# Transposed softmax with split row maxima and one PSUM ring, in a four-block attention kernel

### What does this kernel compute?

```python
def _attention(q, k, v, causal):            # block S (causal) and block C
    scores = jnp.einsum('bhld,bhmd->bhlm', q, k) / np.sqrt(KD).astype(q.dtype)
    if causal:
        scores = jnp.where(mask, -jnp.inf, scores)
    probs = jax.nn.softmax(scores, axis=-1)
    return jnp.einsum('bhlm,bhmd->bhld', probs, v)
...
qh = q.reshape(Bt, H, Lt, KD)               # no transpose: a head is 16 rows of q
kh = k.reshape(Bt, H, Lt, KD)
...
scores = jnp.einsum('bhqd,bhkd->bhqk', Q, K) * scale      # block 0
attn = jax.nn.softmax(jnp.where(context_mask[:, None, None, :], scores, -jnp.inf), axis=-1)
```

### Which lines change?

In blocks 0, S and C the scores are computed twice. A first pass (S) has one row tile of 32 rows for every two heads, four of them, one PSUM bank each; VectorE only reduces it to row maxima, negated (M). The maxima are split into three bf16 parts that add up to the float32 value (X), turned by a bf16 matmul (NT) and copied to MXT. A second pass (ST) computes keys by queries, and a bf16 matmul with a selector adds the maxima inside PSUM; ScalarE takes the exponential from PSUM straight into PT. The steps E, T and the subtraction stay in block 3 alone. q and k of S and q of C are reshaped by VectorE's transpose of 32 x 32 blocks instead of through DRAM; v of S and the context's k and v still go through DRAM. The two rings of two banks become one ring of four banks for each slot. One transposing load of the small rows is replaced by a load and a TensorE transpose (shape), the layer norms' addition of epsilon moves from GpSimd to VectorE, and the orders of all steps and the merging of the two slots are new.

```diff
+RING = {
+    "shape": (1, "a"), "cT": (1, "a"), "k": (1, "a"), "v": (1, "a"), "kv1": (1, "a"), "xT": (1, "a"), "q": (1, "a"),
+    "q1": (1, "a"), "ckv": (1, "a"), "ckT": (1, "a"), "vS": (1, "a"), "NT": (1, "a"), "ST": (4, "a"), "PV": (1, "a"),
+    "ONT": (1, "a"), "f1": (1, "a"), "q3": (1, "a"), "v3": (1, "a"), "T": (1, "a"), "PV3": (1, "a"),
+    "S": (4, "d"), "S3": (2, "d"), "OTT": (1, "d"), "OUT": (1, "d"), "qk": (1, "d"), "qc": (1, "d"), "k3": (1, "d"),
+    "f2": (1, "d"), "OUT3": (1, "d"),
 }
-def units(block):
-    if block == "S":
-        return [(p, qt, half) for p in range(2) for qt, half in ((0, 0), (1, 0), (1, 1))]
-    return [(p, qt, 0) for p in range(2) for qt in range(2)]
-def last_tile(block, p):
-    return 2 * max(u for u, (pp, _, _) in enumerate(units(block)) if pp == p) + 1
+BANKS = 4
...
+        if name not in RING:
+            continue
+        n, by = RING[name]
+        at += at % 2 if n > 1 else 0
+        parts = 2 if n > 1 else 1
+        st.banks = [(at + j) % BANKS for j in range(n)]
+        for b in st.banks:
+            if b in holder:
+                other, done = holder[b]
+                st.room[other] = max(done, st.room.get(other, 0))
+        st.full, st.empty = count[by]
+        for j, b in enumerate(st.banks):
+            holder[b] = (by, st.empty + 1 + j * parts // n)
+        st.parts = parts
+        count[by][0] += parts
+        count[by][1] += parts
+        at += n
...
+        QT = [u[:, 0:4 * T].rearrange("p (t m n) -> p t m n", t=2, m=2) for u in U]
+        KT = [u[:, 4 * T:8 * T].rearrange("p (t m n) -> p t m n", t=2, m=2) for u in U]
+        KC = [u[:, 8 * T:8 * T + 4 * C].rearrange("p (t m n) -> p t m n", t=2, m=2) for u in U]
...
+                if st.name == "qk" or st.name == "qc":
+                    b = bank(st)
+                    for k, tile in enumerate((QT, KT) if st.name == "qk" else (QT,)):
+                        src = b[:, k * D:(k + 1) * D].rearrange("p (b d) -> p b d", d=HD)
+                        ins = dve.transpose(tile[s][:, i, :, :].rearrange("p m (a b) -> p b m a", b=HD),
+                                            src[:, :, None, :].to_broadcast([P, HD, 2, HD]))
+                    ins.then_inc(d_empty[s], 1)
...
+                if st.name == "M":
...
+                    n = P * (1 + qt) if blk == "S" else C
+                    x = AT["S", blk, i, s]
                     for e in range(2):
+                        dve.wait_ge(d_full[s], x.full + 1 + e)
+                        src = PS[s][:, x.banks[2 * e]:x.banks[2 * e] + 2, 0:2 * n].rearrange("p a (m n) -> p a m n", m=2)
+                        dve.tensor_reduce(MX[s][:, p, qt, 4 * e:4 * e + 4].rearrange("p (a m) -> p a m", a=2), src, AX.X,
+                                          ALU.max, negate=True).then_inc(d_empty[s], 1)
+                if st.name == "X":
+                    dve.wait_ge(d_empty[s], cleared("S", blk, 2 * i + 1, s))
+                    top = MX[s][:, i, :, :].rearrange("p q (j m) -> p q j m", j=4)
+                    rest = MXR[s][:, :, :].rearrange("p q (j m) -> p q j m", j=4)
+                    part = MXB[s][:, i, :, :].rearrange("p q (j r) -> p q j r", j=4)
+                    own(dve.tensor_copy(part[:, :, :, 0:2], top))
+                    own(dve.tensor_tensor(rest, top, part[:, :, :, 0:2], ALU.subtract))
+                    own(dve.tensor_copy(part[:, :, :, 2:4], rest))
+                    dve.tensor_tensor(part[:, :, :, 4:6], rest, part[:, :, :, 2:4], ALU.subtract).then_inc(max_split[s], 1)
...
-                if st.name == "M":
...
-                    p, qt, half = units(blk)[i]
-                    nh = 2 if blk == "S" and qt == 1 else 4
-                    n = C if blk != "S" else T if qt == 1 else P
-                    d = BANK_NO["S", blk, i, s][1]
-                    tiles = [bank(s, d + e)[:, 0:nh * n].rearrange("p (h n) -> p h n", h=nh) for e in range(2)]
-                        done = own_later(dve.tensor_reduce(NM[s][:, (2 * i + e) % RING, 0:nh], tiles[e], AX.X, ALU.max,
-                                                           negate=True))
...
-                        dve.tensor_tensor(probs(s, blk, 2 * i + e)[:, 0:nh * n].rearrange("p (h n) -> p h n", h=nh),
...
+            def room(st):
+                for by, done in st.room.items():
+                    pe.wait_ge((a_empty if by == "a" else d_empty)[st.slot], done)
...
+                if st.name == "S":
...
+                        n = P * (1 + qt) if blk == "S" else C
+                        if blk == "S":
+                            if i == 0:
+                                pe.wait_ge(consts, 3)
+                            for j in range(4):
+                                pe.matmul(tiles[j][:, 0:2 * n].rearrange("p (m n) -> p m n", m=2)[:, :, n - P:n], IDB[:, :],
+                                          CAUSAL[:, None, :].to_broadcast([P, 2, P]), start=True, stop=False,
+                                          skip_group_check=True)
+                        for m in range(2):
+                            for j in range(4):
+                                rows = slice(32 * j, 32 * j + HD)
+                                keys = (KT if blk == "S" else KC)[s][rows, p, m, 0:n]
+                                ins = pe.matmul(tiles[j][:, m * n:(m + 1) * n], QT[s][rows, p, m, qt * P:(qt + 1) * P], keys,
+                                                start=(blk == "C" and m == 0), stop=True, skip_group_check=True)
+                                if m == 1 and j % 2 == 1:
+                                    ins.then_inc(d_full[s], 1)
...
+                if st.name == "NT":
+                    pe.wait_ge(max_split[s], SPLIT_NO[blk, i])
+                    if blk == "0":
+                        pe.wait_ge(consts, 1)
+                    b = bank(st)
+                    for qt in range(2):
+                        ins = pe.matmul(b[:, qt * P:(qt + 1) * P], MXB[s][:, i, qt, :], IDB[:, :], start=True, stop=True)
+                    ins.then_inc(a_full[s], 1)
...
-                if st.name == "S":
...
-                    else:
-                        nh, h0, n, n0 = (4, 0, P, 0) if qt == 0 else (2, 2 * half, T, P)
-                        for e in range(2):
-                            pe.matmul(tiles[e].rearrange("p (h n) -> p h n", h=nh)[:, :, n0:n], IDB[:, :],
-                                      CAUSAL[:, None, :].to_broadcast([P, nh, P]), start=True, stop=False,
-                                      skip_group_check=True)
-                        for e in range(2):
-                            keys_of = KM[s][rows[e], p, :].rearrange("p (h n) -> p h n", h=4)[:, h0:h0 + nh, 0:n]
-                            pe.matmul(tiles[e].rearrange("p (h n) -> p h n", h=nh), Q[s][rows[e], p, qt * P:(qt + 1) * P],
-                                      keys_of, start=False, stop=True, skip_group_check=True).then_inc(d_full[s], 1)
...
+                if st.name == "ST":
+                    p, kt = (i // 2, i % 2) if blk == "S" else (i, 0)
+                    pe.wait_ge(a_empty[s], cleared("NT", blk, p, s))
+                    room(st)
+                    tiles = [PS[s][:, k, :] for k in st.banks]
+                    n, q0, w = (P, kt * P, T - kt * P) if blk == "S" else (C, 0, T)
+                    if blk == "S":
+                        for j in range(4):
+                            pe.matmul(tiles[j][:, 0:2 * w].rearrange("p (m n) -> p m n", m=2)[:, :, 0:P], IDB[:, :],
+                                      CAUSALT[:, None, :].to_broadcast([P, 2, P]), start=True, stop=False,
+                                      skip_group_check=True)
+                    for m in range(2):
+                        for j in range(4):
+                            if blk == "0":
+                                rows = slice(32 * j, 32 * j + 32)
+                                keys, queries = KM[s][rows, p, m, :], Q[s][rows, p, :]
+                            else:
+                                rows = slice(32 * j, 32 * j + HD)
+                                keys = KC[s][rows, p, m, :] if blk == "C" else KT[s][rows, p, m, kt * P:(kt + 1) * P]
+                                queries = QT[s][rows, p, m, q0:T]
+                            pe.matmul(tiles[j][0:n, m * w:(m + 1) * w], keys, queries, start=(blk != "S" and m == 0), stop=False,
+                                      skip_group_check=True)
+                    for m in range(2):
+                        for j in range(4):
+                            rows = slice(32 * j, 32 * j + 6)
+                            ins = pe.matmul(tiles[j][0:n, m * w:(m + 1) * w], SEL[rows, m, 0:n], MXT[s][rows, p, q0:T],
+                                            start=False, stop=True, skip_group_check=True)
+                            if m == 1 and j % 2 == 1:
+                                ins.then_inc(a_full[s], 1)
...
+                if st.name == "NT":
...
```

(209 more changed lines are left out.)

484 lines of the change are left out of this document (185 added, 299 removed), and 83 rows, old and new, of tables (BANKS, ORDER, TURNS).

### What does the profiler show before the change?

How to read it: one execution, slowest core, us unless ns; L and a number is a source line. 1 busy time by engine, 2 the same in 40 slices (tenths; PEclk the granted TensorE clock), 3 DMA queues, 4 the chain that set the end, 5 groups by cost and what they waited for, 6 DMA issues and landing times.

```text
span 285.9 us, 4360 instructions; the slowest of 8 cores (276.3 to 285.9 us)
## 1 busy us (share of the span) xinstructions
PE 249.3 (87%) x1580; PEld 174.6 (61%) x1580; DVE 167.0 (58%) x334; ACT 144.0 (50%) x312; POOL 66.1 (23%) x97
## 2 busy tenths in 40 slices
PE   2589998768899997899776699999999999999992
PEld 1554566546364454567553445887978878878682
DVE  5067684688814788477346678620452548987125
ACT  4844987642432767487333567453023226685600
POOL 4240020612000200200508000130144015436503
PEclk9999999999999999799799989999999999999999
DMA  6799464261176764850022290000000000000001
GB/s 133 251 315 314 127 214 116 98 236 34 37 95 142 92 89 95 248 47 2 0 37 55 44 305 2 2 0 2 0 0 2 0 1 3 0 2 0 2 18 55
DMA packets 51819, 23.00 MB, mean 80 GB/s; under 512 B 44838, under 2 KB 48774, under 8 KB 50518
## 3 DMA queue, kind: packets, MB, share of 16 engines
q1 hardware_dynamic: 50502, 18.52, 26.5%
q0 software_dynamic: 576, 3.15, 3.4%
q10 hardware_dynamic: 720, 1.06, 1.5%
HBM read 18.06 MB, written 4.66 MB: 79 GB/s over the span
## 4 chain that ended last, share of the span: by engine, by line
PE 57%; DVE 12%; DMA 9%; ACT 7%; POOL 5%; SPq 4%; issue 3%; POOLq 0%; DVEq 0%; ACTq 0%
PE PA L1004 15%; PE PD L1004 11%; PE PA L1177 8%; DMA XN<-scratch 4%; PE PD L1153 3%; PE PA L1185 3%; PE PA L1207 3%; PE PD L1166 2%; PE PD L1139 2%; DVE BN L950 2%; DMA PT<-scratch,ROW 2%; POOL RSTD L541 2%; POOL VAR L537 2%; PE PA L1043 2%; DVE XN L966 2%
## 5 line engine op out<-in xcount | busy, mean ns | idle before, releaser
L860 DVE TENSOR_REDUCE NM<-PD 128x4 f32<-128x480 f32 (+2 forms) x72 | 44.7, 662 | 36.4 <-PE PD L1166 12.5
L864 DVE TENSOR_TENSOR PB<-PD,NM 128x480 f32<-128x480 f32 (+1 forms) x68 | 42.0, 660 | 0.0
L748 ACT ACTIVATE PB<-PB 128x480 f32<-128x480 f32 (+1 forms) x68 | 39.1, 612 | 4.7 <-DVE PB L864 4.6
L1177 PE MATMUL PA<-ID,PB 128*120 128x128 f32 (+1 forms) x272 | 38.6, 281 | 0.9 <-ACT PT L765 0.3
L1177 PEld LDWEIGHTS PA<-ID,PB 128*120 128x120 f32 (+1 forms) x272 | 30.2, 140 | 14.2 <-issue 8.2
L765 ACT ACTIVATE PT<-PA 120x512 f32<-120x512 f32 (+1 forms) x56 | 31.6, 597 | 11.6 <-PE PA L1177 11.4
L1004 PE MATMUL PA<-XT,W 128*128 128x256 f32 x144 | 33.4, 382 | 0.2 <-issue 0.2
L1004 PEld LDWEIGHTS PA<-XT,W 128*128 128x128 f32 x144 | 26.6, 190 | 4.5 <-issue 0.9
L537 POOL TENSOR_TENSOR VAR<-MV,EPS 128x2 f32<-128x2 f32 (+1 forms) x10 | 5.9, 585 | 100.2 <-DVE MV L952 100.2
L1004 PE MATMUL PD<-W,WIDE 128*128 128x256 f32 x128 | 28.7, 381 | 0.0
L1004 PEld LDWEIGHTS PD<-W,WIDE 128*128 128x128 f32 x128 | 23.9, 190 | 4.0 <-issue 0.8
(11 more groups left out here) (151 smaller groups left out, 375.3 us busy)
## 6 DMA issues: line engine op xcount, KB each, us to landing
W<-wall SPq DMA_DIRECT2D x9, 1024.0 KB, 12.8
scratch<-WIDE SPq DMA_DIRECT2D x12, 128.0 KB, 1.8
scratch<-WIDE SPq DMA_DIRECT2D x6, 240.0 KB, 2.7
W<-wall ACTq DMA_DIRECT2D x4, 256.0 KB, 8.1
ROW<-rows SPq DMA_DIRECT2D x1, 1024.0 KB, 18.7
OT<-scratch SPq DMA_DIRECT2D x16, 64.0 KB, 2.9
X<-x SPq DMA_DIRECT2D x2, 256.0 KB, 7.4
XN<-scratch SPq DMA_DIRECT2D x8, 64.0 KB, 3.8
```

The lines of the kernel that those rows point to most:

```text
L748: act.activation(p, p, ACT.Exp).then_inc(exp_done[s], 1)
L860: done = own_later(dve.tensor_reduce(NM[s][:, (2 * i + e) % RING, 0:nh], tiles[e], AX.X, ALU.max, negate=True))
L864: dve.tensor_tensor(probs(s, blk, 2 * i + e)[:, 0:nh * n].rearrange("p (h n) -> p h n", h=nh), tiles[e], NM[s][:, (2 * i + e) % RING, 0:nh ...
L1177: ins = pe.transpose(b[0:n, j * P:(j + 1) * P], probs(s, blk, i)[:, j * n:(j + 1) * n], ID[:, :])
```

### What were the times without the change?

| | us |
|---|---|
| median of 3 runs (lowest, highest) | 287.15 (284.52, 297.93) |
| span of the profiled execution, slowest core | 285.9 |
| TensorE busy (PE) | 249.3 (87%) |
| VectorE busy (DVE) | 167.0 (58%) |
| ScalarE busy (ACT) | 144.0 (50%) |
| GpSimd busy (POOL) | 66.1 (23%) |

### Faster or slower?

The kernel now needs 1.7% more time.

The kernel after the change takes 289.35 us (median; 287.79 to 291.21), the kernel before 287.32 us. The ratio is 1.017, with a 95% interval of 1.010 to 1.023. The forecast was 262 us. In some executions of any of these kernels the cores of one die are slower at a lower clock; such executions are in the medians, and the ratios leave them out.

The account below looks back on a forecast made before the run. It took TensorE to bound the kernel: about 23 us net off its work and some 3 us for reshapes, with 1 us back for the ring, 287.15 - 26 + 1 = 262 us; 80% between 247 and 277 us.

Parts of the forecast that it names:

- reshapes of q and k: TensorE, reshapes of q and k with their transposes: some 3 us more taken off.
- That TensorE bounds the kernel: Blocks of 16-wide heads: TensorE fullest, 48.4 of 55 and 44.3 of 50 us busy; only its share counts in full.
- Transposes at 4 x 38.6 / 272 = 0.57 us for each tile: TensorE, 56 of 72 tiles: transposes no longer needed, 0.57 us for each tile, 32 us removed.
- First and second scores together cost what the first did: TensorE, both score passes: with four 32-row matmuls side by side, together they cost what the first scores did before.
- Bf16 products at 9 us: TensorE: bf16 products for maxima and masks and the NT products add some 9 us, an estimate.
- One microsecond for the serial steps of the single ring: Single ring: S and ST take all four banks of a slot, so scores wait for reductions; 1 us given back.
- Clock close to full: Three blocks of 16-wide heads: the granted clock is close to full where the change acts; no time allowed for it.
- The opposite case in the forecast,: Score passes: four-row tiles do not overlap, some 25 us more, TensorE empty during reductions, 291 us; slower by over 2%: 0.05.

### Why the forecast of 262 us was wrong

The forecast was 25 us below the kernel before; the measured time is 2 us above it. The main cause is that the change took little time from TensorE, the engine that bounds this kernel. Its work fell by 12 us where the forecast took off 26 us, half clock in block C cost 7 us of that again, and its idle time grew by 6 us where the forecast had 1 us. TensorE's busy time, clock included, went from 249.3 to 246.0 us, where the forecast needed some 223. With the first score pass and the maxima left out alone, the kernel took 0.913 of the time before, instead of 1.017: they cost some 30 us, more than the 25 us that the rest of the change had gained.

The clock can be taken out of most of the sum. Core 6 of the kernel before ran at full clock up to its last microsecond. Core 4 of the kernel after, altered only to use 32 rows instead of 16 in the scores of block C, had full clock until it reached F. The two cores from end to end, and the one low stretch in F:

```profile
0.00:276.30 276.30, 244.47 (x1580) 172.38 (x1580) 166.12 (x334) 143.74 (x312) 67.12 (x97) 1.00 0.33 83
...
0.00:270.70 270.70, 232.43 (x2010) 171.80 (x2010) 150.51 (x337) 109.39 (x225) 54.47 (x79) 0.99 0.25 74
...
194.70:209.90 15.20, 15.20 (x60) 12.92 (x61) 3.83 (x10) 1.86 (x4) 1.08 (x1) 0.81 0.00 1
```

TensorE's work is summed over their timelines from the start of one group of instructions to the start of the next (or its duration, where shorter), so that overlapping pipeline ends are not counted twice.

| TensorE, us | forecast | measured |
|---|---|---|
| transposes of the 56 tiles | -32 | -28 (35.9 to 8.0) |
| reshapes of q and k | -3 | -3 (3.8 to 1.1) |
| second score pass, in float32 | 0 | +2 (28.2 to 29.9) |
| masks, maxima and NT, in bf16 | +9 | +12 (7.0 to 18.8) |
| transposes of OT | 0 | +2 (5.7 to 7.4) |
| clock of 0.81 in F (15.2 x 0.19) | 0 | +3 |
| work | -26 | -12 (244.5 to 232.4) |
| idle time | +1 | +6.4 (31.8 to 38.2) |
| half clock in block C | 0 | +7 |

The last column adds to +1.4 us against the -25 that the forecast gave, and the measured medians differ by +2. The clock in F belongs to the one execution with 32-row scores and not to the kernel after, whose profiled execution had full clock there; without it the work fell by 15 us. As a check, core 0 of the kernel after, at full clock but for block C and its last microseconds, spans 277.4 us against the 276.3 us of core 6 before.

- *That TensorE bounds the kernel:* right. VectorE lost 16.5 us of work and ScalarE 33.8 us, and none of it came back as time. With the first pass left out, the span of core 0 fell by 27.9 us, and TensorE's busy time by 27.3 us.
- *Transposes at 4 x 38.6 / 272 = 0.57 us for each tile:* mis-sized. The busy time of a group counts the pipeline's end of each burst, which the next burst overlaps (four transposes last 0.66 us, and the next group starts after 0.49 us). From start to start a tile is 0.50 us (35.9 us for 72 tiles).
- *First and second scores together cost what the first did:* right within 2 us. A causal score pair before took 1.06 us from start to start for 512 columns in each of two tiles. After, 256 columns in each of four tiles take 0.66 us and 512 columns 1.08 us (first pass, all at full clock, in block S). The page TensorEngine Tiling (Array Packing) of the Trainium skill, section Theoretical Speedup, gives up to four times for 32 rows. The traces agree as far as they go: four tiles of 512 columns take the time of two, and at 256 columns a little is lost.
- *Bf16 products at 9 us:* mis-sized, 12 us. The causal mask of a step takes 0.54 us, half of what 512 columns of scores behind it take, and it is now needed in both passes.
- *One microsecond for the serial steps of the single ring:* mis-sized. In the two runs compared above idle time grew from 4.3 to 6.3 us in S, and from 4.1 to 9.7 us in C (43.0 less 33.3), the block in which it grew most. That the ring does it is not shown, because the order of the two slots (the two sequences of a core) changed too. The results of the blocks up to C (512 columns) and those of F (256 columns), with the first and the last start in us, for core 6 before and then core 0 after:

```profile
L925 DVE TENSOR_TENSOR X<-PD,X x8: 678/691/692, 49.2 to 198.8; 128x512 f32<-128x512 f32 x8
L930 DVE TENSOR_TENSOR X<-PD,X x4: 412/425/425, 191.7 to 221.8; 128x256 f32<-128x256 f32 x4
...
L925 DVE TENSOR_TENSOR X<-PS,X x8: 691/691/692, 53.8 to 187.5; 128x512 f32<-128x512 f32 x8
L930 DVE TENSOR_TENSOR X<-PS,X x4: 418/424/425, 207.4 to 218.7; 128x256 f32<-128x256 f32 x4
```

  Before, one slot's work of F (first result at 191.7 us) ran beside the end of the other slot's C (198.8 us). After, both slots are through C by 187.5 us and F gives its first result 20 us later, so F no longer runs beside the waits of C.
- *Clock close to full:* this step failed outright, and at 7 us it is the largest single term of the miss. The forecast took the clock of the rows before for granted. In C the 16-row scores ran at half clock for 17 to 20.5 us on every core, gaps filled or not; with 32 rows at the same columns and count the clock stayed full there (but for 3.4 us on two cores), and the block took 43.0 us instead of 50.0.
- *The opposite case in the forecast,* 291 us, in which four-row tiles do not overlap and both score passes cost double, came near the time by luck: the four tiles do overlap.

The 30 us of the first pass and the maxima explain why the kernel gained nothing, but not most of the miss: the forecast had 44 us for scores, masks and maxima together (28 + 7 + 9), and the traces show 48.7 us (29.9 + 18.8).

The page TensorE: Matmul & The Clock Gate of the Trainium skill, section What's actually happening, ties the half rate to an engine that has been idle. The trace does not agree in block C: TensorE was busy 19.7 of the 22.0 us from 166 to 188 us on core 1, at a mean granted clock of 0.53, and 13.8 of the 17.8 us before, at full clock. The measurement decides.

What stays open is the early part. Cores that lose the clock in block 0 end it up to 7.6 us later (65.2 against 57.6 us), and as the slowest core counts, this alone can hide as much of a gain. Loading the awaited rows first did not cure it, and no run shows its cause. Whether the rows in use or the data in them raise the clock is also open, and so is what the new order of the slots adds to the idle time.

### What carries over to other kernels?

Price a rewrite on the engine that bounds, from start to start and not by busy sums, and price what is added (here masks and maxima in both passes) as carefully as what is removed; here the relief on two engines that were not full bought nothing. Before counting on small row tiles, look at the granted clock while they run: a step with 16 rows in use took 1.96 us at half clock, and 1.15 us, like one with 32 rows, at full clock. On eight cores compare the stages of each core, since an early dip on one of them can decide the time.

### What did the runs show of the hardware that was not expected?

- The granted clock fell to half during dense scores of 16 rows (TensorE busy 19.7 of 22.0 us) and stayed full in the same schedule with 32 rows, whose upper half held data of its own.
- In block S, where each step of 16-row scores has four full-height bf16 mask products in front, the clock stayed full on five of the eight cores and fell for 6.8 us on the other three. The same mix in block C shortened the low stretch on seven cores but did not remove it, so the rows of the scores are not the whole of it.
- The fall is not tied to idle time right ahead of it: TensorE was busy 16.1 of 19 us there with fillers in the gaps, and the clock fell at the same steps.
- There is a third granted clock, 0.81 of full speed. The kernel with 32-row scores had it in F on cores 4 to 7, for 15.2 us, and the profiled executions of the kernels before and after had none of it. TensorE was busy in all of the 15.2 us.
